# SyncE's steps written out, and the first two windows' h made from gathered rows of x

## The diff under test

SyncE's steps for all windows are written out, so its addresses and semaphore values are constants, and the base of a window is loaded once into a register (as `ahead`) and kept until its nodes are stored. GpSimd gathers, before the table exists, rows of x for windows 0 and 1 straight from the input into the x half of the gather buffers; the head gets eight more steps that transpose and project these rows and write their h into the other half. All engines enter the windows after these steps. In the steps around the last window VectorE takes the sums of the window before it ahead of other work and `normalise_nodes` after the last dot, ScalarE sets the last window's ids before its last tanh, and TensorE's `dense` waits for `z1`.

```diff
...
     NP = len(PIECE_CHUNKS)
     ROW = 2 * P
     STEPS = [range(a, min(a + STEP, BLOCKS)) for a in range(0, BLOCKS, STEP)]
+    EARLY_STEPS = [(w, c) for w in range(2) for c in range(NC)]
+    HEAD_STEPS = len(STEPS) + len(EARLY_STEPS)
     CHECK_STEP, FALLS_STEP, BRANCH_STEP = 5, 9, 10
     PIECE = STEP * (len(STEPS) // PIECES)
     TURNS = (FINAL - 2) // BUFS
...
 
         block = ctx.enter_context(nc.Block())
 
+        def head_shape(s):
+
+            if s < len(STEPS):
+                return P, len(STEPS[s]) * D
+            return D, len(CHUNKS[EARLY_STEPS[s - len(STEPS)][1]]) * P
+
         def pipeline(e, step):
 
             def turn(t, k):
...
 
         def edge_at(b):
             return E - W if b.known and b.n == FINAL else b.n * W
+
+        def final(b):
+            return b.known and b.n == FINAL
 
         def follows(b, n):
 
...
             sp.dma_start(table[LAST * P:N, :], hx[0:LAST_NODES, LAST, :]).then_inc(table_out, 16)
 
             def base_at(b):
-                return sp.value_load(base_i[0:1, b.n:b.n + 1] if b.known else base_i[0:1, bass.ds(b.n, 1)],
-                                     min_val=0, max_val=N - P)
+                return sp.value_load(base_i[0:1, b.n:b.n + 1], min_val=0, max_val=N - P)
 
             def load_edges(b):
                 sp.dma_start(edge[b.two][:, :, :],
...
                     sp.dma_start(y_old[:, :], out[N - P:N, :]).then_inc(old_in, 16)
 
             def step(third, before, prev, b, nxt, ahead):
-                stores_at = base_at(third) if exists(third) else None
-                nodes_at = base_at(b) if exists(b) else None
-                h_at = base_at(ahead) if exists(ahead) and follows(ahead, 2) else None
+                if exists(ahead) and follows(ahead, 2):
+                    bases_at[ahead.n] = base_at(ahead)
                 if exists(nxt):
                     if follows(nxt, 2):
 
-                        sp.wait_ge(consts, 5)
                         sp.wait_ge(scored[NC - 1], nxt.n - 1)
                     load_edges(nxt)
                 if exists(b):
                     if follows(b, 2):
 
-                        sp.wait_ge(consts, 5)
                         sp.wait_ge(ids_set, b.n - 1)
                     load_row(b)
                     if follows(b, BUFS):
 
-                        sp.wait_ge(consts, 5)
                         sp.wait_ge(y_done, b.n - (BUFS - 1))
-                    load_nodes(b, nodes_at)
+                    load_nodes(b, bases_at[b.n])
                 if exists(ahead) and follows(ahead, 2):
-                    sp.wait_ge(consts, 5)
                     sp.wait_ge(h_left_set, ahead.n - 1)
                     load_indices(ahead)
-                    load_h(ahead, h_at)
+                    load_h(ahead, bases_at[ahead.n])
                 if exists(third):
-                    store_nodes(third, stores_at)
+                    store_nodes(third, bases_at.pop(third.n))
 
             def general_tile(t):
 
...
                 sp.wait_ge(stored, 16 * (len(POOLED) + 3))
             with sp.Else():
                 sp.wait_ge(table_out, 16 * (len(STEPS) + 1))
+                bases_at = {n: base_at(at_block(0, n)) for n in range(2)}
                 for n in range(2):
-                    load_h(at_block(0, n), base_at(at_block(0, n)))
-                pipeline(sp, step)
+                    load_h(at_block(0, n), bases_at[n])
+                for n in range(-1, WINDOWS + 3):
+                    step(*(at_block(0, n + j) for j in (-3, -2, -1, 0, 1, 2)))
                 sp.wait_ge(stored, 16 * (WINDOWS + 1))
 
 
...
             pool.affine_select(out=ident[:, :], in_=ident[:, :], compare_op=ALU.not_equal, fill=1.0,
                                base=0, pattern=[[-1, P]], channel_multiplier=1).then_inc(consts, 1)
 
+            for b in (at_block(0, n) for n in range(2)):
+                pool.wait_ge(index_in[b.four], 32)
+                for c, tiles in enumerate(CHUNKS):
+                    for g in tiles:
+                        pool.indirect_dma_start(got[b.four][:, g, D:2 * D], None, x,
+                                                bass.IndirectOffsetOnAxis(ap=src_i[b.four][:, g:g + 1], axis=0))\
+                            .then_inc(gathered[b.four][c], 16)
             pool.wait_ge(consts, 5)
 
             def gather(third, before, prev, b, nxt, ahead):
-                if not exists(b):
+                if not exists(b) or not follows(b, 2):
                     return
                 freed, loaded = b.n - (BUFS - 1), (b.fours + 1) * 32
                 if not b.known:
...
 
             def copy_xT(s):
 
-                n = len(STEPS[s]) * D
+                p, n = head_shape(s)
                 act.wait_ge(xT_ps, s + 1)
                 if s >= 2:
 
                     act.wait_ge(h_ps, s - 1)
-                act.activation(xT[s % 2][:, 0:n], ps_hd[s % 2][:, 0:n], ACT.Copy).then_inc(xT_sb, 1)
+                act.activation(xT[s % 2][0:p, 0:n], ps_hd[s % 2][0:p, 0:n], ACT.Copy).then_inc(xT_sb, 1)
 
             def place_x(k):
 
...
                 a, z = k * PIECE, (k + 1) * PIECE if k < PIECES - 1 else BLOCKS
                 act.activation(hx[:, a:z, D:2 * D], x_piece[k][:, :, :], ACT.Copy).then_inc(x_set, 1)
 
-            for s in range(len(STEPS)):
+            for s in range(HEAD_STEPS):
                 copy_xT(s)
                 if s % (PIECE // STEP) == 0 and s // (PIECE // STEP) < PIECES:
                     place_x(s // (PIECE // STEP))
...
                     copy_hot(nxt, 1)
                 if exists(prev):
                     weigh(prev, 1)
+                if final(b):
+                    set_ids(b)
+                    tanh(b, 3)
                 if exists(before):
                     copy_sum_prod(before)
                 if exists(prev) and carried(prev):
                     copy_carry(before)
                 if exists(third):
                     deviation(third)
-                if exists(b):
+                if exists(b) and not final(b):
                     tanh(b, 3)
                     set_ids(b)
 
...
                                         ident[:, :])
                 last.then_inc(xT_ps, 1)
 
+            def transpose_early(s):
+                w, c = EARLY_STEPS[s - len(STEPS)]
+                pe.wait_ge(gathered[w][c], 16 * len(CHUNKS[c]))
+                pe.wait_ge(xT_sb, s - 1)
+                for k, g in enumerate(CHUNKS[c]):
+                    last = pe.transpose(ps_hd[s % 2][0:D, k * P:(k + 1) * P], got[w][:, g, D:2 * D], ident[:, :])
+                last.then_inc(xT_ps, 1)
+
             def project(s):
                 pe.wait_ge(xT_sb, s + 1)
                 if s >= 2:
 
                     pe.wait_ge(h_sb, s - 1)
-                for k in range(0, len(STEPS[s]), 2):
-                    last = pe.matmul(ps_sc[s % 2][:, k * D:(k + 2) * D], xT[s % 2][:, k * D:(k + 2) * D],
-                                     watt2T[:, :], start=True, stop=True)
+                if s < len(STEPS):
+                    for k in range(0, len(STEPS[s]), 2):
+                        last = pe.matmul(ps_sc[s % 2][:, k * D:(k + 2) * D], xT[s % 2][:, k * D:(k + 2) * D],
+                                         watt2T[:, :], start=True, stop=True)
+                else:
+                    for k in range(len(CHUNKS[EARLY_STEPS[s - len(STEPS)][1]])):
+                        last = pe.matmul(ps_sc[s % 2][:, k * D:(k + 1) * D], xT[s % 2][0:D, k * P:(k + 1) * P],
+                                         watt2T[0:D, 0:D], start=True, stop=True)
                 last.then_inc(h_ps, 1)
 
 
-            for s in range(len(STEPS)):
-                transpose_x(s)
+            for s in range(HEAD_STEPS):
+                if s < len(STEPS):
+                    transpose_x(s)
+                else:
+                    transpose_early(s)
                 if s == 0:
                     pe.wait_ge(w_sb, 1)
                 if s >= 1:
...
                     pe.matmul(a_falls, falls[0:ROWS, :], ones[0:ROWS, :], start=True, stop=True)
                     pe.matmul(a_bases, ones_row[:, :], bases[:, 0:WINDOWS + 1], start=True, stop=True)\
                         .then_inc(head_ps, 1)
-            project(len(STEPS) - 1)
+            project(HEAD_STEPS - 1)
             pe.wait_ge(w12_in, 32)
             pe.transpose(ps_misc[:, 0:D], w12[:, :, :].rearrange("o a i -> o (a i)"),
                          ident[0:D, 0:D]).then_inc(w_ps, 1)
...
             def dense(b):
 
                 pe.wait_ge(spT_sb, b.n + 1)
+                if final(b):
+
+                    pe.wait_ge(own["z1"], b.n)
                 pe.matmul(a_out, sum_prodT[:, :], w12T[:, :], start=True, stop=True).then_inc(out_ps, 1)
 
             pe.wait_ge(ones_set, BUFS)
             pe.wait_ge(w_sb, 2)
             pe.wait_ge(numbers_set, 1)
-            pe.wait_ge(h_sb, len(STEPS))
+            pe.wait_ge(h_sb, HEAD_STEPS)
```

(28 more changed lines are left out.)

## What the kernel has to compute

```python
h_trans = features @ Watt_w.T + Watt_b
h_src = h_trans[src]
h_dst = h_trans[dst]
e_raw = jnp.sum(h_dst * jnp.tanh(h_src + e_r), axis=-1, keepdims=True)
e_ij = leaky_relu(e_raw * scaling)
max_score = jax.ops.segment_max(e_ij, dst, num_segments=num_nodes)
exp_e = jnp.exp(e_ij - max_score[dst])
denom = jax.ops.segment_sum(exp_e, dst, num_segments=num_nodes)
alpha = exp_e / (denom[dst] + 1e-09)
h_neigh = jax.ops.segment_sum(features[src] * alpha, dst, num_segments=num_nodes)
h_out = leaky_relu((x + h_neigh) @ W1_w.T + W1_b + (x * h_neigh) @ W2_w.T + W2_b)
return _layernorm(x + h_out)
```

## The kernel as it stood

| | |
|---|---|
| time, median of 3 | 3136.12 us (3130.34 to 3136.13) |
| profiled execution: time, span | 3138.61 us, 3136.8 us |
| PE, PEld busy | 1595.0 us (51%), 1352.8 us (43%) |
| POOL busy | 1583.2 us (50%) |
| ACT busy | 1404.2 us (45%) |
| DVE busy | 1258.9 us (40%) |
| DMA, mean over the span | 60 GB/s |

### One profiled run, no edit

How to read it: one execution, slowest core, us unless ns; L and a number is a source line. 1 busy time by engine, 2 the same in 40 slices (tenths; PEclk the granted TensorE clock), 3 DMA queues, 4 the chain that set the end, 5 groups by cost and what they waited for, 6 DMA issues and landing times.

```text
span 3136.8 us, 45039 instructions
## 1 busy us (share of the span) xinstructions
PE 1595.0 (51%) x11357; PEld 1352.8 (43%) x11357; DVE 1258.9 (40%) x7377; ACT 1404.2 (45%) x3896; POOL 1583.2 (50%) x1674
## 2 busy tenths in 40 slices
PE   4345555554555555455555545555554555554455
PEld 3244444444444444444444444444444444444444
DVE  2243344344334444443443443344344334444434
ACT  2244444444444444444444444444444444444445
POOL 3535555555555555555555545555555555554551
PEclk7555555555555555555555555555555555555555
DMA  5212222222222222222222222222222222222220
GB/s 174 55 51 60 55 59 59 58 58 58 59 56 59 58 59 58 58 58 60 55 59 58 58 58 58 59 56 58 58 58 58 59 55 59 58 58 58 58 59 23
DMA packets 169471, 187.56 MB, mean 60 GB/s; under 512 B 126210, under 2 KB 126422, under 8 KB 169443
## 3 DMA queue, kind: packets, MB, share of 16 engines
q0 software_dynamic: 53280, 109.22, 13.7%
q1 hardware_dynamic: 115185, 77.11, 9.0%
q10 hardware_dynamic: 978, 0.91, 0.1%
HBM read 177.02 MB, written 10.07 MB: 60 GB/s over the span
## 4 chain that ended last, share of the span: by engine, by line
issue 35%; PE 33%; DVE 15%; ACT 10%; another core or an unknown queue 7%; DMA 1%; DVEq 0%; ACTq 0%; SPq 0%
PE ps_acc L905 20%; ACT weight L726 7%; PE ps_hd L862 7%; DVE hot L1106 4%; DVE ps_row L1149 3%; DVE edge L1128 2%; PE ps_row L874 2%; PE ps_acc L920 1%; DVE edge L1117 1%; PE ps_acc L904 1%; DVE dst_rel L1080 1%; DVE edge_max L1159 1%; PE ps_spare L911 1%; ACT hotT L679 1%
## 5 line engine op out<-in xcount | busy, mean ns | idle before, releaser
L582 POOL DMA_INDIRECT got<-table,src_i x1665 | 1582.1, 950 | 1491.4 <-issue 1372.7
L905 PE MATMUL ps_acc<-got,weight 128*128 128x65 f32 x3330 | 794.0, 423 | 296.0 <-ACT weight L726 200.4
L905 PEld LDWEIGHTS ps_acc<-got,weight 128*128 128x128 f32 x3330 | 735.2, 329 | 370.0 <-DVE sums L1178 249.0
L862 PE MATMUL ps_hd<-h,hotT 128*128 128x64 bf16 x4995 | 386.0, 240 | 853.7 <-issue 835.9
L862 PEld LDWEIGHTS ps_hd<-h,hotT 128*128 128x128 bf16 x4995 | 337.2, 132 | 922.3 <-issue 886.9
L696 ACT ACTIVATE edge<-edge 128x256 f32<-128x256 f32 (+1 forms) x444 | 176.8, 398 | 1131.0 <-DVE edge L1117 965.6
L726 ACT ACTIVATE weight<-hot,arg 128x128 f32<-128x128 bf16 x1665 | 506.3, 384 | 4.6 <-DVE arg L1165 4.6
L1212 DVE RECIPROCAL rstd<-std 128x1 f32<-128x1 f32 x111 | 18.2, 164 | 824.3 <-issue 652.4
L1149 DVE TENSOR_TENSOR_SCAN ps_row<-row_gap,row_max,ps_row 1x256 f32<-1x256 f32 x109 | 81.0, 743 | 656.4 <-PE ps_row L874 656.4
L1128 DVE CUSTOM_DVE_ANT_0 edge<-edge,ps_hd 128x64 f32<-128x64 f32 x1665 | 268.4, 214 | 160.5 <-ACT edge L696 82.0
L847 PE MATMUL ps_hot<-ident,hot 128*128 128x128 bf16 x1665 | 219.3, 310 | 164.1 <-DVE hot L1106 134.8
(11 more groups left out here) (117 smaller groups left out, 1356.1 us busy)
## 6 DMA issues: line engine op xcount, KB each, us to landing
edge<-in_edge_attr SPq DMA_DIRECT2D x111, 480.0 KB
got<-table,src_i POOLq DMA_INDIRECT x1665
table<-hx SPq DMA_DIRECT2D x12, 512.0 KB
hw<-table SPq DMA_DIRECT2D x111, 32.0 KB
xw<-in_x SPq DMA_DIRECT2D x111, 32.0 KB, 2.1
out<-y_out SPq DMA_DIRECT2D x111, 32.0 KB
x_piece<-in_x SPq DMA_DIRECT2D x3, 768.0 KB, 7.6
row_i<-in_dst SPq DMA_DIRECT2D x110, 1.0 KB
```

The lines of the kernel that those rows point to most:

```text
L582: pool.indirect_dma_start(got[b.four][:, g, 0:2 * D], None, table, bass.IndirectOffsetOnAxis(ap=src_i[b.four][:, g:g + 1], axis=0))\
L862: last = pe.matmul(expanded(g), hotT[b.two][:, g, :], h3[b.two][:, part, :], start=(part == 0), stop=(part == 2))
L905: last = pe.matmul(a_sum, weight[:, g, :], got[b.four][:, g, D:2 * D + 1], start=(g == 0), stop=(g == TILES - 1))
```

## Forecast, written ahead of the run

The chain of waits was put 35% on engines waiting for nothing the profile shows, 33% on TensorE's matmuls, 1% on DMA. Savings of 10 + 4 + 3, or 17 us, gave 3119 us, with a range of 3045 to 3143.

## On the chip

The edit cost 12.8% of the run time.

The changed kernel is slower: 3537.98 us against 3136.12 us, a ratio of 1.1281 with a 95% interval of 1.1255 to 1.1307. The profiled executions have spans of 3520.1 and 3136.8 us, so 383 us are to be found.

A forecast was written before the change was run, and what follows sets the result against it.

The forecast's parts named there:

- SyncE is not what the steps wait for: Steady steps: DMA queue issues and landings hold only 1% of the chain of waits, so SyncE does not set the pace.
- its faster steps give 10 us back: Steady steps: one base load and constant addresses return a tenth of a microsecond a step, 11 us, counted as 10.
- perhaps SyncE's register work feeds TensorE's crawl: Steady steps: SyncE's late load and TensorE's slow expansion matmuls share a time; if linked, part comes back.
- The early gathers end at 42 us: Head: 30 gathers of 1.25 us, done early, end near 42 us and land near 45.
- the opening slips by some 7 us: Head: pipeline opening moves from 43.80 to about 51 us, first add from 50.72 to near 56.
- the first two windows give it back and 4 us more: Windows 0 and 1: no wait for GpSimd, so shorter steps repay the later opening and perhaps 4 us more.
- The reordered last window saves 3 us: Around the last window: the new order of work should save about 3 us.
- The strongest way to the slow side: Head: later opening not made up, steady steps unchanged; costs 8 us, about 3144 us. Slower by over 0.2%: chance 0.18.

## Afterwards

### Why the prediction was wrong

The main cause of the slower time is SyncE's written-out steps. They issue each window's index loads 2.5 us earlier in the step, and so GpSimd's burst of 15 gathers starts 2.8 us after VectorE's row scan, which runs once a window, instead of 5.2. In the later part of such a burst TensorE's reports, the semaphore updates that tell other engines that its work is done, arrive late. With the earlier burst the reports that are held are those that the whole step waits for: ScalarE's copy of the transposed sums comes 23.5 us after the scan instead of 13.7 (medians), and a window takes 31.29 us instead of 27.45. With SyncE's steps alone the kernel took 1.098 times the time before; with everything but SyncE's steps 1.002 times; with the burst moved back by one more wait of GpSimd, and SyncE left written out, 1.0225 times instead of the 1.128 of the whole change, which was not run beside it.

Point by point:

- *"SyncE is not what the steps wait for", and its faster steps give 10 us back.* This is the step that failed, and the term had the wrong sign: SyncE's steps alone cost 311 us (3437.73 against 3126.43). It was read from the 1% that DMA had in the chain of waits. SyncE was not on the chain, but it decided when the gathers began, and those decided how long the chain's waits were. An engine's small share of the chain says nothing of what comes earlier once that engine is faster.
- *SyncE and TensorE crawl in the same stretch, perhaps SyncE's register work feeds TensorE's crawl.* That they stall together was seen rightly; that one feeds the other did not hold. Both crawl in the later part of a burst of gathers: SyncE's register instructions and base loads took 0.7 us each between 1529.95 and 1542.59 us of the kernel before, and TensorE's expansion ended its crawl with the same burst. With SyncE written out and the burst moved back, the expansion's idle time that nothing in the profile explains was 1001.9 us, against 835.9 before, so it needs no register work of SyncE's loop. The crawl of SyncE was a delay that kept the burst in a good place. Without it TensorE's crawl went (835.9 us fell to 42.1) and ScalarE's wait for the sums grew in its place (286.8 us to 934.4).
- *The early gathers end at 42 us, the opening slips by some 7 us, the first two windows give it back and 4 us more.* The gathers did end at 43 us, but the slip was mis-sized: they held TensorE's reports in the head too (ScalarE idle for 22.61 us), the first add of gathered rows came at 90.58 us against 56 forecast, and the first scan at 117.3 against 111.9. By the seventh scan it was level, at 281.1 against 280.9 us, so the 4 us did not come.
- *The reordered last window saves 3 us,* an estimate without a row. From the last scan to the end it saved 0.7 us.
- *The strongest way to the slow side, a later opening with steady steps unchanged, 3144 us.* It stood just outside the stated range, whose upper end was 3143, and it took 8 us where the opening had been put 7 us later. The steady steps were the ones that changed. With all of the change but SyncE's steps the kernel took 1.0024 times the time before, so the head and the tail together decide little either way.
- *What was left out:* code. Eight more instructions stand in VectorE's head, so its loop lies further on in the program, and code was fetched in its turns: 155 packets in the code queue instead of 18, 25 stalls of VectorE of 4.6 us. On a chip where the changed kernel lost 311 us, 120 idle memsets in the head, which move the loop again, ended the stalls and won back 46. By the Trainium skill, "Runtime: NRT & Kernel Launch", section "Instruction fetch mechanics", the instruction memory of most engines holds two blocks, and a taken branch whose target is not among them forces a fetch before execution goes on. The trace agrees that the stall stands at the turn of the loop with code packets in it; the packets of that queue were 8 KB each, where the page speaks of blocks of 16 KiB.

What stays open is why TensorE's reports wait. That gathers hold them is shown: in one execution with 8 gathers instead of 15 in the looped windows (the rest left out) the report came 1.7 us after the last issue in the window looked at, the burst ended 8.6 us earlier, and the kernel took 2656 us. Which resource the reports and the crawling instructions wait for was not tried. It was not tried either which of SyncE's three edits (one base load instead of three, constant addresses, no loop) frees it most.

### What to carry to other kernels

A queue that issues loads is a clock for all that the loads release: before it is made faster, ask which burst will start earlier, and what will stand in the step where the burst then lies. Where such a place matters, hold it with an explicit wait and not with a slow program; here one wait of GpSimd on VectorE's exponents left a ratio of 1.0225, where the change without it had 1.128 and SyncE's steps alone, on the chip of that run, 1.098. After an edit in front of a loop, compare the packets of the code queue: a loop that had stayed loaded can start to be fetched again, as here in one window of four.

### What the runs showed of the hardware

A burst of GpSimd's gathers (15 in a row, 1.25 us each) did not disturb the others from its start. In the kernel before, a transpose 5.7 us into the burst (median) was copied by ScalarE 2.1 us behind its end; in the changed kernel, 8.1 us into the burst, 11.0 us behind it, and TensorE's semaphore updates came up to 13 us late. In the later part of the burst SyncE's register operations took 0.70 us each, and 0.04 us behind it, and TensorE's matmuls started 1.4 to 2.8 us apart (from 1532.0 to 1542.6 us of the kernel before). By the Trainium skill, "SBUF — State Buffer", section "Who interferes with whom", DMA never contends with a compute engine. By that rule leaving out gathers that nothing waits for would not move TensorE's reports; the measurement decides, and here, with 7 of 15 left out, they moved from 13 us to 3 us behind the transpose in the windows shown. The rows show late reports, not slow operands (twelve matmuls took 2.82 us in the middle of a burst), so they do not say that the two meet in SBUF.

The loss differed between chips: SyncE's steps alone cost 9.8% on one and 8.4% on another, with the burst 2.7 and 2.8 us after the scan, and the sums were copied 23.4 us after the scan on the first and 19.8 on the second. The kernel before differed by 0.9% between the two (3126.43 and 3097.68 us).
